# Two projections of a windowed-attention kernel take 128 tokens as stationary operand, and the window copy of x is reordered

## The edit

The copy `xw` holds its 32 windows in another order: window k of patch j goes to slot 16*(j//2) + j%2 + 2*k, so that the two windows that share a place in the two patches of one half lie side by side. Values then take both windows, 128 pixels, as one stationary operand of 64 x 128 and write all 128 partitions of the bank with one product, where there were two of 64 x 64. The feed-forward takes 128 neighbouring pixels of a row in the same way. The score projection and the scores read `xw` at the new places; their products keep their shapes.

```diff
@@ -403,6 +403,10 @@
             if isinstance(n1, int):
                 return n1 - 2, n1 - 1, n1, n1 + 1
             return e.snap(n1 - 2), e.snap(n1 - 1), n1, e.snap(n1 + 1)
+
+        def slots(j):
+            first = 16 * (j // 2) + j % 2
+            return slice(first, first + 15, 2)
 
         def loaded(e, n1, par):
 
@@ -524,7 +528,7 @@
                                    ALU.mult).then_inc(s_nrm[q][a], 1)
 
             def windows(par, j):
-                pool.tensor_copy(xw[:, 8 * j:8 * j + 8].rearrange("c k (h w) -> c k h w", w=WS),
+                pool.tensor_copy(xw[:, slots(j)].rearrange("c k (h w) -> c k h w", w=WS),
                                  xt[par][:, 1:WS + 1, 64 * j:64 * j + 64].rearrange("c h (k w) -> c k h w", w=WS))\
                     .then_inc(xw_ok[j], 1)
 
@@ -809,7 +813,8 @@
                 for b in range(2):
                     for a in range(2):
                         k, c, o = 2 * j + (a ^ b), slice(a * C, a * C + C), slice(b * C, b * C + C)
-                        last = mm(bank[B_G[j][a ^ b]][o, :], g_w[c, :], xw[c, 8 * k:8 * k + 8].rearrange("c k w -> c (k w)"))
+                        last = mm(bank[B_G[j][a ^ b]][o, :].rearrange("c (k w) -> c k w", k=8), g_w[c, :],
+                                  xw[c, slots(k)])
                 last.then_inc(g_ps[j], 1)
 
             def project_values(q, n1):
@@ -818,11 +823,10 @@
                     p.wait_ge(xw_ok[j], n1)
                 p.sem_inc(ready, 1)
                 for k in range(8):
-                    for pp in range(2):
-                        for a in range(2):
-                            c = slice(a * C, a * C + C)
-                            last = mm(bank[B_V[q][a]][64 * pp:64 * pp + 64, 64 * k:64 * k + 64],
-                                      xw[c, window(q, pp, k // 2, k % 2)], val_w[c, :])
+                    for a in range(2):
+                        c = slice(a * C, a * C + C)
+                        both = xw[c, 16 * q + 2 * k:16 * q + 2 * k + 2].rearrange("c pp w -> c (pp w)")
+                        last = mm(bank[B_V[q][a]][:, 64 * k:64 * k + 64], both, val_w[c, :])
                 last.then_inc(v_ps[q], 1)
 
             def scores(q, n1):
@@ -836,7 +840,8 @@
                             w = window(q, pp, m, e)
                             for a in range(2):
                                 c = slice(a * C, a * C + C)
-                                last = mm(bank[B_S[q][a]][64 * e:64 * e + 64, 64 * k:64 * k + 64], g[c, w], xw[c, w])
+                                last = mm(bank[B_S[q][a]][64 * e:64 * e + 64, 64 * k:64 * k + 64], g[c, w],
+                                          xw[c, 16 * q + 2 * (2 * m + e) + pp])
                 last.then_inc(s_ps[q], 1)
 
             def components(r):
@@ -866,12 +871,9 @@
 
                 p.sem_inc(ready, 1)
                 for h in range(WS):
-                    for up in range(2):
-                        w0 = 128 * q + 64 * up
-                        for a in range(2):
-                            c = slice(a * C, a * C + C)
-                            last = mm(bank[B_F[q][a]][64 * up:64 * up + 64, C * h:C * h + C], x1[c, h, w0:w0 + 64],
-                                      ffn_w[c, :])
+                    for a in range(2):
+                        c = slice(a * C, a * C + C)
+                        last = mm(bank[B_F[q][a]][:, C * h:C * h + C], x1[c, h, 128 * q:128 * q + 128], ffn_w[c, :])
                 last.then_inc(f_ps[q], 1)
 
             def transpose_probs(q, n1):
```

## The program it belongs to

```python
qk = conv1x1(x, qk_w, qk_b);  q, k = jnp.split(qk, 2, axis=1)
v = conv1x1(x, v_w, v_b)
qw, kw, vw = (to_windows(q), to_windows(k), to_windows(v))     # (windows, 64 tokens, 64 channels)
attn = softmax(jnp.einsum('ntc,nsc->nts', qw, kw) * SCALE, axis=-1)
ow = jnp.einsum('nts,nsc->ntc', attn, vw)
attn_out = conv1x1(from_windows(ow, B, H, W), out_w, out_b) * gate
ms = conv1x1(relu(conv3x3(x, ms1_w) + ms1_b), ms2_w, ms2_b)    # 64 -> 32 -> 64 channels
x1 = x + attn_out + ms
h = gelu(layernorm(x1) @ fc1_w.T + fc1_b)
out = x1 + h @ fc2_w.T + fc2_b                                 # layer 2 works on `out`
```

## Where the time went without the edit

| | |
|---|---|
| median of 3 runs | 4466.82 us (4457.54 to 4479.71) |
| the profiled execution | 4459.82 us, its span 4458.0 us |
| mean granted TensorE clock | 0.965 of full speed |
| TensorE matmul (PE) | 3879.2 us busy, 87% of the span, 99554 instructions |
| TensorE weight load (PEld) | 2433.7 us busy, 55%, 99554 instructions |
| VectorE | 3232.3 us, 73% |
| ScalarE | 2920.5 us, 66% |
| GpSimd | 2773.4 us, 62% |
| DMA | 549.64 MB, mean 123 GB/s |

### Its profile

One profiled execution on the slowest core, in us unless ns is written; L12 is line 12 of the kernel. 1 busy time (PEld: TensorE's weight loads), 2 busy tenths in 40 slices (PEclk: granted clock), 3 DMA queues, 4 the chain that ended last, 5 costly groups with the idle time before them and its releaser, 6 DMA issues. The chain is left out here.

```text
span 4458.0 us, 227797 instructions
## 1 busy us (share of the span) xinstructions
PE 3879.2 (87%) x99554; PEld 2433.7 (55%) x99554; DVE 3232.3 (73%) x12790; ACT 2920.5 (66%) x4823; POOL 2773.4 (62%) x1847
## 2 busy tenths in 40 slices
PE   0799999999999999989999999899999996267998
PEld 0455555555555555555555555555555554146665
DVE  0588888888888888878878888888888885055333
ACT  4677777777777777767777777766666664003444
POOL 2477777777777777767777777677777776000000
PEclk9999999999999999999999999999999998667999
DMA  9333333333333333323333333222222222945999
GB/s 305 94 100 100 100 98 100 100 100 93 100 100 100 98 100 97 102 85 103 100 96 100 98 100 103 72 64 66 63 63 63 63 62 86 290 157 194 340 340 336
DMA packets 385448, 549.64 MB, mean 123 GB/s; under 512 B 28305, under 2 KB 242609, under 8 KB 383089
## 3 DMA queue, kind: packets, MB, share of 16 engines
q1 hardware_dynamic: 382416, 521.97, 37.8%
q10 hardware_dynamic: 288, 13.11, 1.4%
q0 software_dynamic: 1792, 0.52, 0.2%
HBM read 358.27 MB, written 176.16 MB: 120 GB/s over the span
## 5 line engine op out<-in xcount | busy, mean ns | idle before, releaser
L733 DVE SCALAR_TENSOR_TENSOR act_h<-bank,rstd,ffn_b 128x64 f32<-128x64 f32 x4096 | 808.8, 275 | 477.6 <-PE bank L799 477.0
L519 POOL TENSOR_TENSOR rstd<-vare,minus_half 128x16 f32<-128x16 f32 x256 | 744.4, 2908 | 564.6 <-DVE vare L724 564.6
L799 PE MATMUL bank<-xt,conv_w 64*32 64x512 f32 (+1 forms) x18432 | 1068.1, 595 | 20.1 <-issue 18.9
L533 POOL TENSOR_TENSOR act_f<-act_h 128x1024 f32<-128x1024 f32 x256 | 599.5, 2364 | 312.5 <-ACT act_h L630 312.5
L799 PEld LDWEIGHTS bank<-xt,conv_w 64*32 64x32 f32 x18432 | 426.6, 106 | 556.8 <-issue 543.1
L711 DVE BATCH_NORM_STATS2 stats<-x1t 128x6 f32<-128x64 f32 x4096 | 543.0, 211 | 102.6 <-ACT x1t L625 98.9
L612 ACT ACTIVATE hid<-bank,conv_b 128x512 f32<-128x512 f32 x256 | 161.9, 684 | 679.9 <-PE bank L799 679.9
L533 POOL TENSOR_TENSOR x1f<-x1t 128x1024 f32<-128x1024 f32 x256 | 600.1, 2364 | 0.0
L523 POOL TENSOR_TENSOR prob<-prob,rden 128x512 f32<-128x512 f32 x512 | 517.4, 1038 | 17.1 <-DVE rden L704 17.1
L799 PE MATMUL bank<-ffn_w,x 64*64 64x64 f32 x16384 | 313.9, 221 | 87.3 <-issue 86.6
L799 PEld LDWEIGHTS bank<-xw,g 64*64 64x64 f32 x16384 | 278.9, 136 | 182.9 <-issue 182.4
(11 more groups left out here) (144 smaller groups left out, 6696.6 us busy)
## 6 DMA issues: line engine op xcount, KB each, us to landing
xt<-in_x SPq DMA_DIRECT2D x624, 256.0 KB, 2.9
out<-stage SPq DMA_DIRECT2D x256, 512.0 KB, 8.0
xg<-in_x SPq DMA_DIRECT2D x384, 256.0 KB, 2.9
mode_columns<-zs SPq DMA_DIRECT2D x512, 80.0 KB
work<-mode_columns SPq DMA_DIRECT2D x40, 1024.0 KB, 10.8
xs<-in_x SPq DMA_DIRECT2D x8, 4096.0 KB, 20.8
w<-in_w ACTq DMA_DIRECT2D x2, 6400.0 KB, 55.2
xt<-in_x SPq DMA_DIRECT2D x8, 384.0 KB, 3.1
```

The costliest lines, as they stand in the source:

```text
L519: pool.tensor_tensor(rstd[:, q], vare[:, q], minus_half[:], ALU.pow).then_inc(rstd_ok[q], 1)
L533: pool.tensor_tensor(dst[:, k], src[:, 0], src[:, 1], op).then_inc(done[k], 1)
L733: last = v.scalar_tensor_tensor(out=act_h[:, q, h, a * C:a * C + C], in0=bank[B_F[q][a]][:, h * C:h * C + C], scalar=rstd[:, q, h, a:a + 1 ...
L799: return p.matmul(o, l, r, start=start, stop=stop, skip_group_check=True)
```

## Forecast, written ahead of the run

The prediction took TensorE to bound the strips: 2.5 us more for four half-stages against 1.3 us of issue idle saved, net 1.2 us x 128 strips, so 4467 + 157, about 4625 us, range 4310 to 4770.

## Measured

Run time went up by 2.1%.

The changed kernel takes 4562.97 us (median of 4 runs, 4560.3 to 4567.0), the kernel before 4473.26 us beside it: a ratio of 1.0206, 95% interval 1.0175 to 1.0238. It is slower by 90 us, 0.7 us for each of the 128 strips.

What follows compares the result with a forecast made beforehand.

Steps and rivals of the forecast that it cites:

- TensorE bounds the strips, so the half-stages lie on the path: Strips: TensorE's only long wait is 70.2 us of issue in 1000 us; no other engine holds it up.
- A half-stage would take 16 x 108 = 1.73 us, 2.5 us more a strip: Values and feed-forward: a 128-column load of 108 ns isn't hidden, so each half-stage takes 0.64 us more.
- 1.3 us a strip of issue idle: TensorE before or inside values and feed-forward: this wait should mostly go with fewer, slower-drawn instructions, 1.3 us a strip.
- Net 1.2 us a strip, 157 us, 4625 us: Whole kernel: longer half-stages less saved idle, 1.2 us x 128 strips = 157 us on top of 4467 us.
- GpSimd's reordering costs nothing: Copy into xw: GpSimd copies the same elements in another order, priced at nothing.
- The way to the other side: Values and feed-forward: wide load hidden, half-stage stays 1.09 us, 170 us of idle saved, 4300 us; chance of faster 0.30.

## Looking back

### Why the prediction was right, and where its sizes were off

The main cause of the slower time is the width of the stationary operand. (A half-stage is the values or the feed-forward of one half of a strip's columns; a strip has four.) In values and feed-forward each matmul has its own weight load, and loads on one tile of the array follow each other. With 64 columns a tile takes a load and a matmul every 68 ns; with 128 it takes 115 to 121 ns. The change halves the number of matmuls and also the number of tiles that work side by side, so a half-stage still has 16 in a row on each tile and grows from 1.09 to between 1.84 and 1.93 us. Over the span that is 397 us more busy time in the two stages. Taking away half of the moving columns left a half-stage at 1.80 to 1.89 us; taking away half of the stationary columns, with matmuls and tiles as they were, brought it back to 1.08 us. That it is the load of this operand that sets the step is read from its length: 64 columns more make a load 54 ns longer (136 to 190) and the step 47 to 53 ns longer.

Point by point:

- *TensorE bounds the strips, so the half-stages lie on the path:* right. After the change TensorE is busy in 100% of most stretches of 100 us, and the strips keep a nearly constant 28.60 us.
- *A half-stage would take 16 x 108 = 1.73 us, 2.5 us more a strip:* the mechanism was right, the term was too small. The forecast counted the columns of the load, 108 ns, and left out the rest of the step. Both widths show some 7 to 14 ns on top of the columns (68 against 54, 115 to 121 against 108), and the four half-stages together went from 4.4 to 7.58 us, 3.2 us more.
- *1.3 us a strip of issue idle, in which TensorE waits for nothing that the profile shows, would go at these stages:* too small as well. The idle went from 217 us to 6 in the whole kernel, 1.65 us a strip, since it also vanished at the scores and the convolution, and the convolution's busy time fell by 43 us.
- *Net 1.2 us a strip, 157 us, 4625 us:* measured 0.7 us and 4563 us. By the spans, which differ by 103 us, the cost was 397 us where 320 were forecast, and the gain 294 where 166 were. Both were put too low, the gain by more, so the loss came out smaller than forecast; that the two errors cancel in part is luck.
- *GpSimd's reordering costs nothing:* right. The copies take 609 ns where they took 608, and with the new order alone the kernel took 4449.97 against 4452.66 us.
- *The way to the other side, a wide load that stays hidden, so that a half-stage keeps its 1.09 us:* did not happen, and the 128 x 128 transposes that it leaned on did not speak for it. Eight of them take 1.02 us from start to start, 128 ns for each 128-column load and its matmul, which is longer than the 115 to 121 ns here. At their step 16 loads in a row on a tile would take 2.05 us, not 1.09.

What the forecast did not see is that the change has two halves with different worth. With the values alone on 128 tokens the kernel took 4377.71 us against 4454.47 (ratio 0.9844, 0.9814 to 0.9874); with the feed-forward alone 4534.76 us (1.0182, 1.0145 to 1.0220). Each stage pays about 200 us for its loads. One half of the values opens the densest run of small matmuls of a strip, ahead of the scores, and the other stands in it right ahead of the first half of the feed-forward; with the values alone the issue idle is already down to 7 us. The feed-forward's first half ends that run and its second half comes behind the convolution, so it leaves 92 us of idle and, once the values are wide, has nothing left to save.

The idle is a shortage of instructions, and the trace of the kernel before bears this out. Of its 193 pieces in the strips, 177 stand in the middle of a run of matmuls with no semaphore between them. TensorE's instructions arrive in packets of 16 KB on a queue of their own: the change took away 32768 of its instructions, and with them 128 packets and 2.10 MB. That is 64 bytes an instruction, and 128 matmuls with their loads a packet. Of the 193 pieces, 182 end 1.2 to 1.6 us after such a packet landed; a moment picked at random lies there in 8 or 9 cases of 100. Packets landed hardly ever less than 3.4 us apart (1% of the intervals), but at 64 matmuls in 1.09 us a packet is used up in 2.2 us. With 32 matmuls in 1.08 us it lasts 4.3 us, and with 32 wide ones in 1.9 us it lasts 7.6 us. The idle fell in this order: with the values in the new order and all else as before it was 202.8 us, with half of the values left out 72.8 us, and with the wide values 7.3 us. No run changed the transfers themselves.

### What to carry to other kernels

Before packing two stationary operands into a wider one, count the tiles of the array that work side by side and the loads that follow each other on one tile: where the moving operand is short (64 columns here), the load sets the step, and a doubled width gives back what the halved count saves. Fewer instructions are worth something of their own where an engine idles inside a run of small ones, but only ahead of the place where it starves, so such a change should be tried stage by stage.

### What the runs showed of the hardware

- The step of a tile grew with the stationary columns and not with the moving ones: 68 ns for 64 stationary columns, 115 to 121 ns for 128, and still 112 to 119 ns for 128 with 32 moving. The Trainium skill, page "TensorE: Matmul & The Clock Gate", section "LDWEIGHTS (loading the stationary operand)", puts a load at its columns divided by 1.2, in ns; the loads here, 136 ns for 64 columns and 190 for 128, differ by 54 ns, and this rule gives 53.
- Load and streaming overlapped on one and the same tile. By estimate, streaming costs about 0.85 ns a column (a 512-column matmul lasts 605 ns, a 64-column one 223), some 55 ns for 64; after a load of 54 it would make 109 ns, and the step was 68 with a single tile in each half of the rows (half of the stationary columns, two tiles). The same page, section "The mechanism", says in its list that a load overlaps matmuls in flight only where the row group differs; the step of 68 ns contradicts that. The paragraph above that list also lets a load run ahead into a background weight buffer; no run here shows such a buffer.
- TensorE ran short of instructions inside runs of small matmuls: 217 us of 4458, in pieces that ended 1.2 to 1.6 us after a packet of 128 matmuls and their loads had landed.
- Less work in the array made the kernel slower: with half of the moving columns in two stages, the convolution behind them took 9.71 us at a mean granted clock of 0.84, between the levels of 1.2 and 2.4 GHz, in place of 8.01 us at full speed. About two strips of three were of the longer kind (30.2 us, and not 28.5).
